# Separable convolution pair with fake quantization: extremes of the first convolution by pairs of steps, single last steps, and loads begun ahead of two stages

## The chip, the cores and the metric

One core of one Trainium2 chip runs the whole program. The metric is the device time of one execution in microseconds (us). The engines are TensorE (PE in the rows; PEld is its weight load), VectorE (DVE), ScalarE (ACT), GpSimd (POOL) and SyncE (SP, which only issues DMAs here); 16 DMA engines move data between HBM and the on-chip memory SBUF.

## What is computed

`x` is 8 images of 128 channels, 192 x 192, float32. Four convolutions follow each other, each on fake-quantized values: depthwise 3x3, pointwise 1x1, ReLU, depthwise 3x3, pointwise 1x1, ReLU, and `x` is added at the end.

```
def fake_quant(x, bits):
    qmax = float(2 ** (bits - 1) - 1)
    scale = jnp.maximum(jnp.max(jnp.abs(x)) / qmax, 1e-08)
    q = jnp.clip(jnp.round(x / scale), -qmax - 1.0, qmax) * scale
    return x + jax.lax.stop_gradient(q - x)
def qconv(x, w, b, groups, pad):
    xq = fake_quant(x, 8)
    wq = fake_quant(w, 4)
    y = jax.lax.conv_general_dilated(xq, wq, ...)
    return y + b[None, :, None, None]
y = qconv(x, w1, b1, groups=C, pad=1)
y = jax.nn.relu(qconv(y, p1, pb1, groups=1, pad=0))
y = qconv(y, w2, b2, groups=C, pad=1)
y = qconv(y, p2, pb2, groups=1, pad=0)
return jax.nn.relu(y) + x
```

The scale of every convolution's input is the largest magnitude of the whole tensor. So no value can be quantized before the last value of the layer before it is known: the program falls into five stages with a reduction between each two.

## The kernel before, in words

An image is worked on in 24 **steps** of 8 rows (`SR`), 12 **pairs** of steps, and 6 **chunks** of 32 rows (`CR`, 4 steps, `SPC`); `x` is loaded in 12 pieces of 16 rows per image (`XE`, 1536 KB each). All large buffers are views of one SBUF tensor, `arena`.

- **Stage 1** (lines 245 to 255, 482 to 496): SP loads `x`, VectorE takes its largest magnitude (line 487).
- **Stage 2**: SP loads `x` again into a ring of six slots (`load2`, line 257, which waits until a slot has been quantized). VectorE quantizes two of every three pieces, ScalarE the third (`quant2`, lines 498 and 743), into an image in SBUF with padded rows; GpSimd copies the border rows between passes of 48 rows (lines 376 to 391); TensorE runs the first depthwise convolution, one step at a time (line 891); ScalarE evacuates each step from PSUM into a stage buffer of three chunks (`evac`, line 735) and stores each full chunk to HBM as `ints1` (`store1`, line 753). VectorE takes, once per chunk, the elementwise maximum and minimum of the chunk's 6144 integers per partition with two running tiles `acc1` (`highest`, `lowest`, lines 514 and 517). Its order of work is written out in `dve_chunk2` (line 520): up to two quantizations, then one chunk's maximum and minimum.
- **Between 2 and 3**: `conv_max` (line 541) folds `acc1` three times by halves (3072, 1536, 768 per partition, line 549) and reduces the rest (line 553); GpSimd combines the partitions (`top_of`, line 366); VectorE works out scale and bias (`scale_of`, line 470). SP waits for all stores of `ints1` and loads the first three chunks for stage 3 (line 302).
- **Stage 3**: `ints1` is loaded, quantized by VectorE and ScalarE (lines 577, 781), multiplied by the first pointwise weights, and only the maximum is kept (lines 584 to 610).
- **Stage 4**: `ints1` is loaded again; per pair of steps VectorE quantizes half a chunk (`quant4`, line 625), TensorE multiplies (line 915), ScalarE applies scale, bias and ReLU (`relu4`, line 808), TensorE runs the second depthwise convolution (line 904), ScalarE and VectorE evacuate (lines 735, 642), and VectorE takes maximum and minimum pair by pair into `acc2` (lines 655, 659). SP stores each chunk as `ints2` (`store2`, line 266). During the last image SP also loads the first five pieces of `x` for stage 5 (`load_x5`, line 316).
- **Between 4 and 5**: `conv_max` again (two folds). After the last convolution step SP loads the sixth piece of `x`, waits for all stores of `ints2` and loads its first three chunks (`load_y2`, lines 337 to 342).
- **Stage 5**: `ints2` is loaded and quantized by VectorE (`quant_y`, line 620), multiplied by the second pointwise weights, scaled by ScalarE (`relu5`, line 839), `x` is added by VectorE (line 704), and ScalarE's queue stores the output.

Each engine's program is its own list in order, and engines meet by semaphores. All of SP's transfers are in one queue (q1), those that ScalarE issues in another (q10). The engines' own code comes from HBM over the queues of kind "instruction", q8 and q14.

Of the kernel before, what the change touches and what calls it, by code (L numbers as in the profile page):

```python
# [5 lines left out]
ALU = mybir.AluOpType  # L6
# [9 lines left out]
NT = 4  # L16
# [9 lines left out]
def separable_convs(nc, x, dw_w, dw_q, dw_b, dw_bq, pw_w, pw_b, eyes, out):  # L26
# [43 lines left out]
    with ExitStack() as ctx:  # L70
# [49 lines left out]
        acc1 = [view(ACC1_AT + k * YW, YW, I16) for k in range(2)]  # L120
# [6 lines left out]
        HW = YW // 2  # L127
# [10 lines left out]
        xring5 = [view(X5_AT + k * XW, XW, F32) for k in range(XS - 1)] + [view(3 * YW, XW, F32)]  # L138
# [97 lines left out]
        def _(sp):  # L236
# [181 lines left out]
        def _(dve):  # L418
# [90 lines left out]
            def highest(i, c, stage, acc, counted, evac, head_evac, first=False):  # L509

                dve.wait_ge(evac, NSTEP * i + (SPC * c + SPC + head_evac))
                if not first:
                    dve.wait_ge(counted, NCH * i + c)
                nc.vector.tensor_tensor(acc[0], stage[c % 3] if first else acc[0], stage[c % 3], ALU.max)  # L514

            def lowest(c, stage, acc, counted, first=False):
                nc.vector.tensor_tensor(acc[1], stage[c % 3] if first else acc[1], stage[c % 3],  # L517
                                        ALU.min).then_inc(counted, 1)

            def dve_chunk2(i, c, first=False, last=False):  # L520
                for q in (2 * c + 3, 2 * c + 4):
                    if q % BPP == 2:
                        continue
                    if q < NQ:
                        quant2(i, q)
                    elif not last:
                        quant2(i + 1, q - NQ)
                highest(i, c, stage1, acc1, p2_stats, p2_evac, HEAD2_EVAC, first and c == 0)
                lowest(c, stage1, acc1, p2_stats, first and c == 0)
# [3 lines left out]
            for c in range(NCH):  # L533
                dve_chunk2(0, c, first=True)
            with dve.Fori(1, NB - 1) as i:
                for c in range(NCH):
                    dve_chunk2(i, c)
            for c in range(NCH):
                dve_chunk2(NB - 1, c, last=True)

            def conv_max(k, v, acc, counted, shift):

                dve.wait_ge(counted, NC if k == 1 else 2 * NC)
                n = acc[0].shape[1] // NT // 2
                both = (ALU.max, ALU.min)
                runs = [a.rearrange("p (g n) -> p g n", g=NT) for a in acc]
                while n >= RUN // 8:
                    for r, op in zip(runs, both):
                        last = nc.vector.tensor_tensor(r[:, :, 0:n], r[:, :, 0:n], r[:, :, n:2 * n], op)
                    link(last)  # L550
                    n //= 2
                for m, op in enumerate(both):
                    last = nc.vector.tensor_reduce(cand[:, m * NT:(m + 1) * NT], runs[m][:, :, 0:2 * n], AX.X, op)
# [57 lines left out]

            scale_of(2)
# [12 lines left out]
            def quant4(i, u):  # L625

                c, h = divmod(u, 2)
                if h == 0:
                    dve.wait_ge(p4_in[c % 3], 16 * (NCH // 3) * i + 16 * (c // 3 + 1))
                if not (isinstance(i, int) and i == 0 and u < 2):  # L630
                    dve.wait_ge(p4_pw, NSTEP * i + (2 * u - 2))
# [399 lines left out]
```

## Time and profile before

| | |
|---|---|
| median of 3 runs (lowest to highest) | 2732.5 us (2730.87 to 2737.52) |
| the profiled execution's own time | 2738.66 us |
| its span, first to last instruction | 2736.9 us |
| busy: PE / DVE / ACT / POOL | 1403.0 (51%) / 1949.8 (71%) / 1413.4 (52%) / 101.8 (4%) us |
| DMA | 972.75 MB, mean 355 GB/s |
| chain that ended last | DMA 53%, PE 21%, ACT 12%, DVE 7%, issue 6% |
| stages 1 to 5 in the span, about | 6 to 365, 365 to 948, 948 to 1216, 1216 to 1868, 1868 to 2737 us |

The chain is followed back from the last instruction, at each step to what released it. "issue" is time in which an engine waited for nothing that the profile shows. All rows below are from this execution, in us from the start of its span. A row of the timeline gives start, duration, engine, line, operation, the operands, how many instructions are merged, and in brackets how long the engine had been idle and what ended that.

### The profile page before, as it was taken

How to read it: one execution, taken by the hardware profiler on the slowest of the kernel's cores; microseconds unless marked ns; L12 is line 12 of the kernel's file. 1: busy time of each engine (PE TensorE's matmuls, PEld its weight loads, DVE VectorE, ACT ScalarE, POOL GpSimd, SP SyncE). 2: the span in 40 equal slices, each digit the busy share in tenths (PEclk: the TensorE clock that was granted, in tenths of full speed). 3: DMA queues.
4: the chain of work that ended last, by engine and by line, in shares of the span. 5: the costliest groups of instructions: out<-in, count | busy, mean ns of one | idle time of the engine just before them, and what ended most of it. 6: DMA issues, size and time to landing. Idle time of an engine off the chain costs nothing.

```text
span 2736.9 us, 106712 instructions
## 1 busy us (share of the span) xinstructions
PE 1403.0 (51%) x48482; PEld 826.6 (30%) x48482; DVE 1949.8 (71%) x1471; ACT 1413.4 (52%) x995; POOL 101.8 (4%) x175
## 2 busy tenths in 40 slices
PE   0000048777777577777888888872322322322232
PEld 0000036555555322225555555551101100110010
DVE  8999969777786799977888888886444444444444
ACT  0000037666666488877888888873333333333332
POOL 0000011111110000000000000000000000000000
PEclk9999999999998799999999999996556565555655
DMA  9999979999999488876888888897999999999999
GB/s 395 425 425 425 425 322 413 427 408 405 408 404 399 174 287 289 287 265 179 246 246 248 246 245 249 247 296 305 430 430 429 429 430 430 429 430 429 430 429 403
DMA packets 147632, 972.75 MB, mean 355 GB/s; under 512 B 12944, under 2 KB 13200, under 8 KB 86928
## 3 DMA queue, kind: packets, MB, share of 16 engines
q1 hardware_dynamic: 126864, 745.85, 72.7%
q10 hardware_dynamic: 20736, 226.50, 19.6%
q8 instruction: 16, 0.26, 0.0%
q14 instruction: 16, 0.13, 0.0%
HBM read 670.31 MB, written 301.99 MB: 355 GB/s over the span
## 4 chain that ended last, share of the span: by engine, by line
DMA 53%; PE 21%; ACT 12%; DVE 7%; issue 6%; SPq 1%; DVEq 0%; ACTq 0%; POOL 0%
DMA arena<-x 26%; DMA arena<-ints 24%; PE psum L904 14%; ACT arena L735 8%; DVE arena L704 3%; PE psum L891 2%; DMA out<-arena 2%; DVE col L487 2%; PE psum L949 2%; ACT arena L787 2%; ACT arena L749 2%; PE psum L944 2%; PE psum L945 2%; DVE arena L577 0%; PE psum L915 0%
## 5 line engine op out<-in xcount | busy, mean ns | idle before, releaser
L915 PE MATMUL psum<-arena,pw_mat 128*128 128x384 f16 x1536 | 402.6, 403 | 652.1 <-DVE arena L620 553.9
L891 PE MATMUL psum<-arena,diag_pair 32*64 32x384 f16 x18432 | 432.2, 342 | 487.3 <-DVE arena L505 377.2
L735 ACT ACTIVATE arena<-psum 128x1536 int16<-128x1536 f32 (+1 forms) x384 | 492.3, 1289 | 256.1 <-PE psum L891 136.2
L847 ACT ACTIVATE arena<-psum,col 128x1536 f32<-128x1536 f32 x192 | 301.2, 1628 | 563.8 <-PE psum L915 503.6
L891 PEld LDWEIGHTS psum<-arena,diag_pair 32*64 32x64 f16 x18432 | 303.1, 110 | 616.2 <-issue 410.2
L904 PE MATMUL psum<-arena,diag 32*32 32x384 f16 x27648 | 367.5, 328 | 92.0 <-ACT arena L735 79.5
L915 PEld LDWEIGHTS psum<-arena,pw_mat 128*128 128x128 f16 x1536 | 144.7, 113 | 876.7 <-issue 708.8
L620 DVE TENSOR_SCALAR arena<-arena,col 128x6144 int16<-128x6144 int16 x48 | 90.2, 1880 | 440.5 <-DMA arena<-ints 440.5
L904 PEld LDWEIGHTS psum<-arena,diag 32*32 32x32 f16 x27648 | 302.4, 88 | 183.8 <-issue 163.5
L487 DVE TENSOR_REDUCE col<-arena 128x1 f32<-128x3072 f32 x96 | 321.8, 3353 | 29.6 <-DMA arena<-x 29.1
L704 DVE TENSOR_TENSOR arena<-arena 128x3072 f32<-128x3072 f32 x96 | 317.9, 3352 | 14.3 <-ACT arena L847 14.3
L817 ACT ACTIVATE arena<-psum,col 128x1536 int16<-128x1536 f32 x192 | 312.8, 1629 | 11.1 <-PE psum L915 11.0
L749 ACT ACTIVATE arena<-arena,col 128x3072 int16<-128x3072 f32 x32 | 94.2, 2944 | 419.3 <-DVEq L495 357.3
L655 DVE TENSOR_TENSOR arena<-arena 128x3072 int16<-128x3072 int16 x96 | 168.8, 1759 | 64.5 <-ACT arena L735 64.5
L505 DVE TENSOR_SCALAR arena<-arena,col 128x3072 int16<-128x3072 f32 x64 | 117.1, 1831 | 131.9 <-PE psum L891 105.5
L584 DVE CUSTOM_DVE_ANT_0 arena<-psum,arena 128x1024 f32<-128x1024 f32 x144 | 173.0, 1222 | 1.9 <-issue 1.8
L659 DVE TENSOR_TENSOR arena<-arena 128x3072 int16<-128x3072 int16 x96 | 167.9, 1748 | 0.0
L514 DVE TENSOR_TENSOR arena<-arena 128x6144 int16<-128x6144 int16 x48 | 160.8, 3349 | 8.0 <-ACT arena L735 8.0
L517 DVE TENSOR_TENSOR arena<-arena 128x6144 int16<-128x6144 int16 x48 | 162.0, 3375 | 0.0
L787 ACT ACTIVATE arena<-psum 128x1024 f32<-128x1024 f32 x144 | 141.9, 1020 | 32.1 <-DVE ymax L584 21.4
L642 DVE TENSOR_SCALAR arena<-psum 128x384 int16<-128x384 f32 x192 | 107.1, 558 | 51.3 <-PE psum L904 50.5
L944 PE MATMUL psum<-arena,pw_mat 128*128 128x512 f16 x288 | 110.8, 385 | 58.8 <-ACT arena L787 31.6
(81 smaller groups left out, 705.5 us busy)
## 6 DMA issues: line engine op xcount, KB each, us to landing
arena<-x SPq DMA_DIRECT2D x282, 1536.0 KB, 29.2
arena<-ints SPq DMA_DIRECT2D x144, 1536.0 KB, 10.8
out<-arena ACTq DMA_DIRECT2D x96, 1536.0 KB, 14.6
ints<-arena ACTq DMA_DIRECT2D x48, 1536.0 KB, 11.8
ints<-arena SPq DMA_DIRECT2D x192, 384.0 KB, 6.0
pww<-pw_w SPq DMA_DIRECT2D x1, 128.0 KB, 2.1
eye_sb<-eyes SPq DMA_DIRECT2D x1, 80.0 KB, 2.0
dwwq<-dw_q SPq DMA_DIRECT2D x1, 45.0 KB, 2.1
```

Of the source, the lines that this page charges most:

```text
L487: nc.vector.tensor_reduce(xmax[:, k:k + 1], xring[k], AX.X, ALU.max, apply_absolute_value=True).then_inc(p1_reduced, 1)
L584: nc.vector.tensor_tensor_reduce(out=pw_diff[w % 2], in0=psum[:, 4 + 2 * (w % 2):6 + 2 * (w % 2), :].rearrange("p k n -> p (k n)"), in1=pw ...
L655: nc.vector.tensor_tensor(high, pair_of_stage(u) if first else high, pair_of_stage(u), ALU.max)
L659: nc.vector.tensor_tensor(low, pair_of_stage(u) if first else low, pair_of_stage(u), ALU.min).then_inc(p4_stats, 1)
L704: nc.vector.tensor_tensor(yout[q % 4], yout[q % 4], xring5[q % XS], ALU.add).then_inc(p5_sum, 1)
L735: nc.scalar.activation(dst, psum[:, bank:bank + banks, 0:TE], ACT.Copy, scale=BITS_ONE).then_inc(evacuated, 1)
L787: nc.scalar.activation(pw_diff[w % 2], psum[:, 2 * (w % 2):2 * (w % 2) + 2, :].rearrange("p k n -> p (k n)"), ACT.Relu).then_inc(p3_evac, 1)
L817: nc.scalar.activation(dst, src, ACT.Relu, bias=rbias2, scale=rscale2).then_inc(p4_relu, 1)
L847: nc.scalar.activation(dst, src, ACT.Relu, bias=obias, scale=oscale).then_inc(p5_relu, 1)
L891: last = nc.tensor.matmul(dst.rearrange("p (r w) -> p r w", w=W), diag_pair[i * QUAD:(i + 1) * QUAD, 3 * m + kw, :], four_apart(img1_f16, ...
L904: last = nc.tensor.matmul(dst.rearrange("p (r w) -> p r w", w=W), diag[i * QUAD:(i + 1) * QUAD, tap, :], four_apart(img2_f16, i, k * SR + ...
L915: last = nc.tensor.matmul(psum[:, bank + j, 0:TE], pw_mat[:, v, :], src, start=True, stop=True)
```

## The change

It has four parts. (a) In stage 2 VectorE takes maximum and minimum per pair of steps, one pair later than before relative to the evacuation, into an `acc1` of half the size; the order of its work is written anew in `dve_pair2`, with a quantization ahead of each pair's extremes. (b) In both convolutions the last pair of the last image is not taken as a pair: the running tiles are folded once, and the last two steps are compared one at a time (`single_steps`); `conv_max` then has one fold left. (c) At the start of stage 4 the first `quant4` is issued before the scale of the next layer is awaited, and ScalarE gives TensorE leave for the first product before it waits for that scale. (d) At the end of stage 4 the three first loads of `ints2` (of image 0, stored long before) are issued ahead of the last chunk's store; the sixth slot of `x` gets memory of its own, and `relu5` gets a wait for the stores whose buffers it overwrites.

```diff
-        acc1 = [view(ACC1_AT + k * YW, YW, I16) for k in range(2)]
+        HW = YW // 2
+        acc1 = [view(ACC1_AT + k * HW, HW, I16) for k in range(2)]
...
-        xring5 = [view(X5_AT + k * XW, XW, F32) for k in range(XS - 1)] + [view(3 * YW, XW, F32)]
+        xring5 = [view(X5_AT + k * XW, XW, F32) for k in range(XS)]
...
+                if last and c == NCH - 1:
+                    for d in range(3):
+                        sp.wait_ge(p4_quant, 2 * NCH * (NB - 1) + 2 * (NCH - 3 + d) + 2)
+                        sp.wait_ge(p4_stored[d], 64)
+                        load_y2(ints2, 0, d)
                 store2(i, c)
-                if last and c < XS - 1:
+                if last:
                     load_x5(0, c)
...
-            sp.wait_ge(p4_conv, NS)
-            load_x5(0, XS - 1)
             for k in range(3):
                 sp.wait_ge(p4_stored[k], 64 * (NC // 3))
-            for c in range(3):
-                load_y2(ints2, 0, c)
...
+            def pair_of(stage, u):
+                c, h = divmod(u, 2)
+                return stage[c % 3].rearrange("p (g n) -> p g n", g=NT)[:, :, 2 * h * TE:(2 * h + 2) * TE]
+            def single_steps(pairs, counted, evacs, head_evac, stage, acc):
+                dve.wait_ge(counted, pairs)
+                high, low = (a.rearrange("p (g n) -> p g n", g=NT) for a in acc)
+                nc.vector.tensor_tensor(high[:, :, 0:TE], high[:, :, 0:TE], high[:, :, TE:2 * TE], ALU.max)
+                nc.vector.tensor_tensor(low[:, :, 0:TE], low[:, :, 0:TE], low[:, :, TE:2 * TE],
+                                        ALU.min).then_inc(counted, 1)
+                for s in range(2):
+                    for evac in evacs:
+                        dve.wait_ge(evac, NS - 1 + s + head_evac)
+                    dve.wait_ge(counted, pairs + 1 + s)
+                    step = stage[(NCH - 1) % 3].rearrange("p (g t n) -> p g t n", g=NT, t=SPC)[:, :, SPC - 2 + s, :]
+                    nc.vector.tensor_tensor(high[:, :, 0:TE], high[:, :, 0:TE], step, ALU.max)
+                    nc.vector.tensor_tensor(low[:, :, 0:TE], low[:, :, 0:TE], step, ALU.min).then_inc(counted, 1)
+            def extremes2(i, u, first=False):
+                dve.wait_ge(p2_evac, NSTEP * i + (2 * u + 2 + HEAD2_EVAC))
+                if not first:
+                    dve.wait_ge(p2_stats, NPAIR * i + u)
...
+            def dve_pair2(i, u, first=False, last=False):
+                q = u + BPP - 1
+                if u and q % BPP != BPP - 1 and q < NQ:
+                    quant2(i, q)
+                if u:
+                    extremes2(i, u - 1, first and u == 1)
+                elif not first:
+                    extremes2(i - 1, NPAIR - 1)
+                if q >= NQ and not last:
+                    quant2(i + 1, q - NQ)
...
+            single_steps(NPAIR * NB - 1, p2_stats, [p2_evac], HEAD2_EVAC, stage1, acc1)
             def conv_max(k, v, acc, counted, shift):
-                dve.wait_ge(counted, NC if k == 1 else 2 * NC)
-                n = acc[0].shape[1] // NT // 2
+                dve.wait_ge(counted, NPAIR * NB + 2)
+                n = TE // 2
-                while n >= RUN // 8:
-                    for r, op in zip(runs, both):
-                        last = nc.vector.tensor_tensor(r[:, :, 0:n], r[:, :, 0:n], r[:, :, n:2 * n], op)
-                    link(last)
-                    n //= 2
+                for r, op in zip(runs, both):
+                    last = nc.vector.tensor_tensor(r[:, :, 0:n], r[:, :, 0:n], r[:, :, n:2 * n], op)
+                link(last)
...
+            quant4(0, 0)
             scale_of(2)
...
-            quant4(0, 0)
             for u in range(NPAIR):
                 dve_pair4(0, u, first=True)
...
             dve_evac4(NB - 1, NSTEP - 1)
-            highest4(NB - 1, NPAIR - 1)
-            lowest4(NPAIR - 1)
+            single_steps(NPAIR * NB - 1, p4_stats, [p4_evac_act, p4_evac_dve], HEAD4_EVAC, stage2, acc2)
...
+            act.sem_inc(p4_relu, HEAD4_RELU)
             act.wait_ge(scale_ready, 2)
-            act.sem_inc(p4_relu, HEAD4_RELU)
...
+                if first and r == 0 and q < 3:
+                    act.wait_ge(p4_stored[q], 64 * (NC // 3))
```

How the instructions stand. First VectorE in the loop over images of stage 2, at the end of an image (before: lines 505, 514, 517 are a quantization, a chunk's maximum and its minimum):

```order
L504 REGISTER_ALU [waits p2_in4]
L505 TENSOR_SCALAR arena<-arena,col 128x16x192 [waits p2_conv]
L511 REGISTER_ALU
L513 REGISTER_ALU [waits p2_evac]
L514 TENSOR_TENSOR arena<-arena 128x6144 [waits p2_stats]
L517 TENSOR_TENSOR arena<-arena 128x6144
L502 ISA
L504 ISA [waits p2_in0]
L505 TENSOR_SCALAR arena<-arena,col 128x16x192 [waits p2_conv]
```

The same place in the change (line 506 is the quantization, 538 and 539 a pair's maximum and minimum):

```order
L535 REGISTER_ALU [waits p2_evac]
L538 TENSOR_TENSOR arena<-arena 128x3072 [waits p2_stats]
L539 TENSOR_TENSOR arena<-arena 128x3072
L503 ISA
L505 ISA [waits p2_in0]
L506 TENSOR_SCALAR arena<-arena,col 128x16x192 [waits p2_conv]
L533 REGISTER_ALU
L535 REGISTER_ALU [waits p2_evac]
L538 TENSOR_TENSOR arena<-arena 128x3072 [waits p2_stats]
L539 TENSOR_TENSOR arena<-arena 128x3072
L505 REGISTER_ALU [waits p2_in1]
L506 TENSOR_SCALAR arena<-arena,col 128x16x192 [waits p2_conv]
```

A pair's extremes now stand between the two first quantizations of the next image, where before one chunk's stood. Next, VectorE at the end of stage 2, from the last full pair to the first reduction, in the change (lines 520 and 521 fold the tiles, 528 and 529 compare one step, 571 is the fold that `conv_max` keeps):

```order
L538 TENSOR_TENSOR arena<-arena 128x3072 [waits p2_stats,p2_evac]
L539 TENSOR_TENSOR arena<-arena 128x3072
L520 TENSOR_TENSOR arena<-arena 128x4x384 [waits p2_stats]
L521 TENSOR_TENSOR arena<-arena 128x4x384
L528 TENSOR_TENSOR arena<-arena 128x4x384 [waits p2_stats,p2_evac]
L529 TENSOR_TENSOR arena<-arena 128x4x384
L528 TENSOR_TENSOR arena<-arena 128x4x384 [waits p2_stats,p2_evac]
L529 TENSOR_TENSOR arena<-arena 128x4x384
L571 TENSOR_TENSOR arena<-arena 128x4x192 [waits p2_stats]
L571 TENSOR_TENSOR arena<-arena 128x4x192
L574 TENSOR_REDUCE col<-arena 128x4 [waits dve_chain]
```

Before, two operations of 6144 and three double folds stood there; the end of stage 4 has the same new rows behind its last evacuation. Last, SP at the end of stage 4, before (line 272 is the store of a chunk, 317 a piece of `x`, 296 a chunk of `ints2`):

```order
L272 DMA ints2<-arena 32x4x1536 [waits p4_evac_dve,p4_evac_act]
L272 DMA ints2<-arena 32x4x1536 x3
L317 DMA arena<-x 128x3072 [waits p4_conv]
L296 DMA arena<-ints2 128x6144 [waits p4_stored2,p4_stored1,p4_stored0]
L296 DMA arena<-ints2 128x6144 x2
```

And in the change:

```order
L296 DMA arena<-ints2 128x6144 [waits p4_stored0,p4_quant]
L296 DMA arena<-ints2 128x6144 [waits p4_stored1,p4_quant]
L296 DMA arena<-ints2 128x6144 [waits p4_stored2,p4_quant]
L272 DMA ints2<-arena 32x4x1536 [waits p4_evac_dve,p4_evac_act]
L272 DMA ints2<-arena 32x4x1536 x3
L317 DMA arena<-x 128x3072
```

The three loads moved ahead of the last store and no longer wait for it.

## Rows read from the trace of the kernel before

**Rows 1.** Stretch: busy PE, PEld, DVE, ACT, POOL; PEclk, DMA share, GB/s.

```profile
440.00:890.00 450.00, 347.30 (x14784) 243.37 (x14767) 342.90 (x128) 290.94 (x180) 54.47 (x51) 0.91 0.99 410
...
960.00:1200.00 240.00, 187.29 (x792) 68.85 (x790) 218.34 (x446) 212.44 (x177) 0.00 (x0) 1.00 0.83 290
...
1900.00:2700.00 800.00, 226.68 (x712) 79.09 (x712) 367.91 (x131) 279.50 (x179) 0.00 (x0) 0.57 1.01 429
```

**Rows 2.** DMA view of 890 to 915 us, rate in 40 equal slices.

```profile
GB/s 256 59 20 39 20 20 20 39 20 20 20 39 315 334 609 315 334 609 20 20 20 20 39 20 20 256 374 315 570 374 315 315 39 20 20 20 39 20 39 20
```

**Rows 3.** Waits within 455 to 930 us: total, times, longest.

```profile
ACT arena L749 <- DMA arena<-x: 62.0, 17, 7.0
...
PE psum L891 <- DVE arena L505: 15.1, 9, 3.8
...
PE psum L891 <- POOL arena L382: 9.5, 7, 1.4
```

**Rows 4.** Groups by line and shape: busy us, mean ns | idle before.

```profile
L655 DVE TENSOR_TENSOR arena<-arena 128x3072 int16<-128x3072 int16 x96 | 168.8, 1759 | 64.5 <-ACT arena L735 64.5
...
L517 DVE TENSOR_TENSOR arena<-arena 128x6144 int16<-128x6144 int16 x48 | 162.0, 3375 | 0.0
...
L549 DVE TENSOR_TENSOR arena<-arena 128x1536 int16<-128x1536 int16 x4 | 3.7, 956 | 0.1
...
L549 DVE TENSOR_TENSOR arena<-arena 128x768 int16<-128x768 int16 x4 | 2.1, 554 | 0.1
```

**Rows 5.** Timeline of the end of stage 2.

```profile
924.72 1.45 ACT L735 ACTIVATE arena<-psum 128x1536 int16<-128x1536 f32 x1 [0.51 <-PE psum L891]
...
928.66 1.45 ACT L735 ACTIVATE arena<-psum 128x1536 int16<-128x1536 f32 x1 [0.52 <-PE psum L891]
...
936.80 6.35 DVE L549 TENSOR_TENSOR arena<-arena 128x3072 int16<-128x3072 int16 x6
943.19 1.81 DVE L553 TENSOR_REDUCE col<-arena 128x4 f32<-128x768 int16 x2
...
948.45 1.35 DVE L577 TENSOR_SCALAR arena<-arena,col 128x4096 int16<-128x4096 int16 x1
```

**Rows 6.** First load of stage 3, issued at 935.36 us: KB, us to landing.

```profile
arena<-ints SPq DMA_DIRECT2D x1, 1536.0 KB, 6.4
```

**Rows 7.** Timeline of the start of stage 4.

```profile
1215.58 0.15 DVE L610 TENSOR_SCALAR col<-col 128x1 f32<-128x1 f32 x1
...
1216.21 0.15 DVE L472 TENSOR_SCALAR col<-col 128x1 f32<-128x1 f32 x1 [0.48 <-POOL col L368]
...
1217.73 2.07 DVE L633 TENSOR_SCALAR arena<-arena,col 128x3072 int16<-128x3072 int16 x2
...
1220.45 1.63 ACT L817 ACTIVATE arena<-psum,col 128x1536 int16<-128x1536 f32 x1 [7.15 <-PE psum L915]
```

**Rows 8.** Timeline of the end of stage 4.

```profile
1849.93 0.51 PE L904 MATMUL psum<-arena,diag 32*32 32x384 f16 x4 [5.77 <-issue]
...
1855.29 0.83 PE L904 MATMUL psum<-arena,diag 32*32 32x384 f16 x21 [0.69 <-issue]
...
1857.34 1.76 DVE L655 TENSOR_TENSOR arena<-arena 128x3072 int16<-128x3072 int16 x1 [0.60 <-ACT arena L735]
...
1868.35 0.27 DVE L698 TENSOR_SCALAR col<-col,pwb 128x1 f32<-128x1 f32 x1
1876.55 1.88 DVE L620 TENSOR_SCALAR arena<-arena,col 128x6144 int16<-128x6144 int16 x1 [7.93 <-DMA arena<-ints]
```

**Rows 9.** DMA queues, 1844.2 to 1847.4 us: packets, MB, share of 16 engines.

```profile
q1 hardware_dynamic: 81, 0.97, 85.1%
```

**Rows 10.** DMA queues in the next tenth of a us, 1847.4 to 1847.5.

```profile
q8 instruction: 1, 0.02, 55.4%
```

**Rows 11.** Timeline of TensorE at the start of stage 2.

```profile
378.00 2.82 PE L891 MATMUL psum<-arena,diag_pair 32*64 32x384 f16 x128 [2.40 <-issue]
...
383.85 5.34 PE L891 MATMUL psum<-arena,diag_pair 32*64 32x384 f16 x127 [3.02 <-issue]
```

More of the change, by code:

```diff
@@ L520, in dve_chunk2 @@
[L520 to L529, printed above, removed]
+            def pair_of(stage, u):
+                c, h = divmod(u, 2)
+                return stage[c % 3].rearrange("p (g n) -> p g n", g=NT)[:, :, 2 * h * TE:(2 * h + 2) * TE]
@@ new lines, in extremes2 @@
+            def extremes2(i, u, first=False):
+                dve.wait_ge(p2_evac, NSTEP * i + (2 * u + 2 + HEAD2_EVAC))
+                if not first:
+                    dve.wait_ge(p2_stats, NPAIR * i + u)
+                high, low = (a.rearrange("p (g n) -> p g n", g=NT) for a in acc1)
+                pair = pair_of(stage1, u)
+                nc.vector.tensor_tensor(high, pair if first else high, pair, ALU.max)
+                nc.vector.tensor_tensor(low, pair if first else low, pair, ALU.min).then_inc(p2_stats, 1)
@@ L531, in _ @@
+            def dve_pair2(i, u, first=False, last=False):
[8 more added lines that the diff above has]
+                    quant2(i + 1, q - NQ)
             quant2(0, 0)
             quant2(0, 1)
-            for c in range(NCH):
-                dve_chunk2(0, c, first=True)
+            for u in range(NPAIR):
+                dve_pair2(0, u, first=True)
@@ L535, in _ @@
             with dve.Fori(1, NB - 1) as i:
[L536 to L539, printed above, removed]
+                for u in range(NPAIR):
+                    dve_pair2(i, u)
+            for u in range(NPAIR):
+                dve_pair2(NB - 1, u, last=True)
+            single_steps(NPAIR * NB - 1, p2_stats, [p2_evac], HEAD2_EVAC, stage1, acc1)
             def conv_max(k, v, acc, counted, shift):
-                dve.wait_ge(counted, NC if k == 1 else 2 * NC)
-                n = acc[0].shape[1] // NT // 2
+                dve.wait_ge(counted, NPAIR * NB + 2)
+                n = TE // 2
@@ L552, in conv_max @@
+                link(last)
                 for m, op in enumerate(both):
-                    last = nc.vector.tensor_reduce(cand[:, m * NT:(m + 1) * NT], runs[m][:, :, 0:2 * n], AX.X, op)
+                    last = nc.vector.tensor_reduce(cand[:, m * NT:(m + 1) * NT], runs[m][:, :, 0:n], AX.X, op)
                 link(last)
@@ L610, in _, with quant4 @@
             nc.vector.tensor_scalar(part[:, 2:3], ytop, 0.0, None, ALU.max).then_inc(part_ready, 1)
+            def quant4(i, u):
+                c, h = divmod(u, 2)
+                if h == 0:
+                    dve.wait_ge(p4_in[c % 3], 16 * (NCH // 3) * i + 16 * (c // 3 + 1))
+                if not (isinstance(i, int) and i == 0 and u < 2):
+                    dve.wait_ge(p4_pw, NSTEP * i + (2 * u - 2))
+                src = yring[c % 3].rearrange("p (j n) -> p j n", j=NT)[:, :, 2 * h * TE:(2 * h + 2) * TE]
+                nc.vector.tensor_scalar(half_int[h].rearrange("p (j n) -> p j n", j=NT), src, requant[:, 1:2], rbias1,
+                                        ALU.mult, ALU.add).then_inc(p4_quant, 1)
+            quant4(0, 0)
             scale_of(2)
```

28 lines of the change are left out of this document (4 added, 24 removed).

## The prediction

> **What bounds the kernel now.** I read the busy times by stage first. In stage 2 the DMA engines are busy 0.99 of the time, no compute engine over 0.77 of it (347.30 us of 450); in stage 5 it is 1.01, at 429 GB/s; stage 3 lies with VectorE, 218.34 us of 240, and DMA at 0.83 [rows 1]. So a saving inside stage 2 or 5 counts only if it makes a transfer end earlier, while at the seams between stages, where the next stage waits for one number, every microsecond counts.
>
> For stage 2 I then looked at its last transfers. From 890 to 915 us the rate falls again and again to 20 GB/s [rows 2]. All 16 engines together make 429, or 27 each [rows 1], so one engine is still working while 15 wait. I take it to be one and the same engine that lags, that paces the stage from its first third on, and that VectorE cannot hurry. The waits agree: ScalarE stands 62.0 us in 17 waits for pieces of `x`, TensorE only 15.1 us for VectorE's quantization [rows 3].
>
> Then the timelines of the three seams. Stage 2 ends in VectorE: the last evacuation ends at 930.11 (928.66 + 1.45), the folds start at 936.80, the reduction at 943.19, and stage 3 begins with the quantization at 948.45 [rows 5]. At the start of stage 4, VectorE hands its number to GpSimd at 1215.73, resumes at 1216.21, quantizes at 1217.73, and ScalarE can begin at 1220.45 [rows 7]. At the end of stage 4 the scale is ready at 1868.62 (1868.35 + 0.27), but the first quantization of stage 5 starts at 1876.55, after 7.93 us of waiting for `ints` [rows 8].
>
> **The change, part by part.** *Extremes by pairs in stage 2.* A pair's operation takes 1.759 us, a chunk's 3.375 [rows 4]. So 192 small ones cost 192 x 1.759 - 96 x 3.375 = 13.7 us more of VectorE in all, over 8 images 1.7 us each. VectorE is busy 342.90 of 450 us [rows 1], so the lagging DMA engine covers it, and I count nothing; without that cover it is at most +13.7, plus what waits behind it (second rival). Below nothing: shorter operations let quantizations start earlier (first rival).
>
> *End of stage 2.* The pair before the last can start when step 22 of 24 is evacuated, at 926.17 (924.72 + 1.45) [rows 5]. From there VectorE has two pair operations, six of 1536 elements (fold, step, step) and two of 768: 2 x 1.759 + 6 x 0.956 + 2 x 0.554 = 10.36 us [rows 4], so the reduction starts at 936.5 in place of 943.19 [rows 5]. The last comparison would begin at about 933.5, after the last evacuation at 930.11, so no evacuation is in the way. Gain 6.7 us. Behind the reduction nothing changes, and the quantization would come at 941.8. Is its data there? The first load of stage 3 is issued at 935.36 and lands 6.4 us later, at 941.8 [rows 6]: just in time, and what is late next. So 6.7 is also about the most that this seam can give. Stage 3 is not bound by DMA, stage 4 still less, so the whole shift is kept.
>
> *Start of stage 4.* The first quantization takes 1.04 us (2.07 for two) and now runs from 1215.73, beside GpSimd's 0.48 us, until 1216.8 [rows 7]. TensorE's product and the start of ScalarE took 1220.45 - 1218.77 = 1.68 us after it, so ScalarE can begin at 1218.45. The scale takes VectorE 1.52 us (1216.21 to 1217.73) and is ready at 1218.3, just before. Gain 2.0 us. If GpSimd cannot run beside the quantization and follows it, it is 1.0.
>
> *End of stage 4.* The statistics gain nothing here. The fold and both steps stand behind VectorE's own last evacuation: 6 x 0.956 + 2 x 0.554 in place of two pair operations, two of 1536 and two of 768, or 6.8 us against 6.5, less the 0.60 us that the first of them waited for ScalarE [rows 4, 8]. The loads are the gain: three of 1536 KB at 429 GB/s need 11.0 us [rows 1, 6] and would be issued at about 1842, so they have landed by 1860, and the quantization can follow the scale: 7.93 us earlier [rows 8]. Nothing is lost later: in both kernels three chunks and six pieces of `x` are there when stage 5 begins, and its next loads wait for its first products. The last chunk's store now stands behind 11 us of loads; `relu5` needs it only two pieces later. The other added waits ask for stores of chunks 3 and 4, or of image 0, long done.
>
> But the loads fill DMA engines that stood idle, and TensorE is fetching code there. It stopped twice for no reason that the profile shows, 5.77 and 0.69 us [rows 8]. In the last 3.2 us of the long stop only loads and stores moved [rows 9], then a packet of instructions [rows 10], and work went on 2.5 us later: TensorE waited for its code behind a transfer. The short stop fell into an idle moment of the DMA, which the new loads fill. What it will cost there is not in the trace; bounds are 0 (the fetch slips in at once) and 11.0 us (it waits for all three loads). Three stops beside loads of the same size are the nearest rows: 5.77, 2.40 and 3.02 [rows 8, 11]. Less 0.69 they make +5.1, +1.7 and +2.3; I take the mean, 3.0. This seam gains 7.9 - 3.0 = 4.9 us.
>
> The Trainium skill, page "DMA: Bandwidth & Descriptors", section "Queues, rings and completion order", says that a DMA engine takes its queues in turn and changes only after a whole packet. A load gives each engine eight rows, so by that rule, with an estimated packet per load, the fetch would wait for one load at most, 0 to 3.7 us, 1.8 in the middle, and the sum below would be 14.8.
>
> **Sum.** 6.7 + 2.0 + 4.9 = 13.6 us. The profiled execution took 2738.66 us, so it would take 2725.1; that execution was 6.2 above the median of the runs, 2732.5, and 1.1 above the slowest of them. On the median: 2732.5 - 13.6 = **2718.9 us**, 0.5% less. About 0.3%, 8.2 us, is what a measurement of this kernel can tell from no change.
>
> **Rivals.** *Stage 2 gets shorter too* (0.12). If the ring of six slots paces it rather than one DMA engine, the quantizations that no longer stand behind 6.7 us of extremes help. TensorE waited 15.1 us for VectorE and 9.5 for GpSimd's border copy [rows 3]; halved with the operations, that is 12.3 us more: 2706.6. Against it: DMA busy 0.99 [rows 1].
>
> *The seam between images gets longer* (0.07, the slower side). The second quantization of the next image now stands behind a pair's extremes that must wait for step 22; TensorE's second step of that image needs it. The price is 2 x 1.759 = 3.5 us at 7 seams, 24.6 us: 2732.5 - 13.6 + 24.6 = 2743.5. It decides if at the seam VectorE is later than the data: ScalarE now waits on average 3.6 us for `x` (62.0 in 17) [rows 3], which just covers it, and before, the first quantization stood behind a whole chunk's 6.7 us. The Trainium skill, page "VectorE: DVE Perf Modes", section on the TRN2 errata, speaks against part (a): each operation pays a fixed cost, so many small tiles pay it many times. The trace agrees: 0.14 us for each operation that is split [rows 4]; by that rule alone the time would be 13.7 us more, 2732.6.
>
> *TensorE's code waits for the whole backlog* (0.13): 11.0 in place of 3.0, so the last seam loses 3.1 us and the sum is 5.6: 2726.9. For it: in those 3.2 us nothing of the code moved while q1 had work [rows 9]. Against: at the start of stage 2 the stops were shorter with more in the queue [rows 11].
>
> *The loads land early, and something else is late in their place at stage 5* (0.08), say the code of an engine: 8.7 remain, 2723.8. That the loads don't move ahead is excluded by their order.
>
> **How the numbers follow.** The forecast has 0.60, and reaches from 2715.9 (no cost of the code, 16.6 us) to about 2723 (1.0 at the start of stage 4, 5.1 for the code: 10.5 us, and a us of the runs' spread). The range takes in the whole backlog, 2726.9, with that spread above it, and reaches towards the first rival below: 2709 to 2728. Left out are the longer seam and most of the shorter stage 2. Faster by over 0.3% means under 2724.3: 0.57 of the forecast, the first rival's 0.12, half of the last one and a little of the backlog, 0.74. Within 0.3%: 0.20. Slower: 0.06.
>
> **What would show it.** Right: stage 2's last evacuation at 930 as before, within 2 us; the reduction 6.4 us behind it and the first quantization of stage 3 within a us of its data's landing; ScalarE's first row of stage 4 about 2.8 us after VectorE's last maximum of stage 3 (4.7 before); no wait for `ints` ahead of stage 5's first quantization; TensorE's two stops near the end of stage 4 together about 9.5 us (6.5 before). Wrong: a last evacuation of stage 2 that moves by 5 us or more either way (first or second rival); a stop of TensorE of over 10 us there (backlog); VectorE idle for several us after the scale of stage 5 (last rival).

## The result, and the profile after

| | before | the change |
|---|---|---|
| median of 8 runs (lowest to highest) | 2735.02 us (2730.87 to 2741.98) | 2725.81 us (2723.07 to 2729.64) |
| the profiled execution's own time | 2738.66 us | 2723.95 us |

The ratio is 0.9971, 95% interval 0.996 to 0.9982: 9.2 us by the medians, 4.9 to 10.9 by the interval, against 13.6 forecast. The two profiled executions lie 14.7 apart. The three runs of before that were shown had a median of 2732.5; with five more it is 2735.02.

In the changed kernel's trace each seam looks much as the prediction said. The end of stage 2, in its timeline (start, duration, engine, line), to be held against [rows 5]:

```profile
913.40 2.95 ACT L763 ACTIVATE arena<-arena,col 128x3072 int16<-128x3072 f32 x1 [5.54 <-DMA arena<-x]
...
917.73 10.93 PE L907 MATMUL psum<-arena,diag_pair 32*64 32x384 f16 x384 [6.55 <-ACT arena L749]
...
928.75 1.45 ACT L749 ACTIVATE arena<-psum 128x1536 int16<-128x1536 f32 x1 [0.52 <-PE psum L907]
...
929.76 0.96 DVE L520 TENSOR_TENSOR arena<-arena 128x1536 int16<-128x1536 int16 x1
...
935.48 1.03 DVE L571 TENSOR_TENSOR arena<-arena 128x768 int16<-128x768 int16 x2
936.55 1.81 DVE L574 TENSOR_REDUCE col<-arena 128x4 f32<-128x768 int16 x2
...
941.95 1.35 DVE L598 TENSOR_SCALAR arena<-arena,col 128x4096 int16<-128x4096 int16 x1 [0.18 <-DMA arena<-ints]
```

The last evacuation ends at 930.20 (930.11 before), the reduction starts 6.35 us behind it (13.08 before), and stage 3 waits 0.18 us for its data. The start of stage 4, the same view, against [rows 7]:

```profile
1207.94 0.15 DVE L631 TENSOR_SCALAR col<-col 128x1 f32<-128x1 f32 x1
1208.02 1.07 DVE L641 TENSOR_SCALAR arena<-arena,col 128x3072 int16<-128x3072 int16 x1
1208.19 1.11 POOL L369 PARTITION_ALL_REDUCE col<-col  x1 [267.86 <-DVE col L631]
...
1209.33 0.15 DVE L473 TENSOR_SCALAR col<-col 128x1 f32<-128x1 f32 x1 [0.24 <-POOL col L369]
...
1211.11 1.63 ACT L831 ACTIVATE arena<-psum,col 128x1536 int16<-128x1536 f32 x1 [5.45 <-DVE col L480]
```

From VectorE's last maximum to ScalarE's first row it is 3.02 us (1211.11 - 1208.09), 4.72 before. GpSimd's reduction takes 1.11 us beside the quantization, so VectorE resumes 0.8 later than forecast. In before it stood alone and took 0.35:

```profile
1215.82 0.35 POOL L368 PARTITION_ALL_REDUCE col<-col  x1 [268.84 <-DVE col L610]
```

The end of stage 4, against [rows 8]:

```profile
1840.74 0.51 PE L920 MATMUL psum<-arena,diag 32*32 32x384 f16 x4 [5.22 <-issue]
...
1848.58 0.78 PE L920 MATMUL psum<-arena,diag 32*32 32x384 f16 x21 [3.17 <-issue]
...
1861.34 0.26 DVE L712 TENSOR_SCALAR col<-col,pwb 128x1 f32<-128x1 f32 x1
1861.52 1.87 DVE L653 TENSOR_SCALAR arena<-arena,col 128x6144 int16<-128x6144 int16 x1
```

No wait for `ints` is left, and TensorE's two stops make 8.39 us (6.46 before). Nothing here says where a third of the forecast went.

### The profile page after: what moved, and what is told of

It is laid out like the page before. It is cut to its first block, busy times and chain, and to the rows that moved or that the text cites. A ratio compares the mean times of both kernels' runs of the same rounds, so it can differ in the third digit from the quotient of the medians.

```text
span 2722.2 us, 106903 instructions
## 1 busy us (share of the span) xinstructions
PE 1402.0 (52%) x48482; PEld 821.4 (30%) x48482; DVE 1959.0 (72%) x1569; ACT 1412.8 (52%) x995; POOL 129.4 (5%) x175
## 4 chain that ended last, share of the span: by engine, by line
DMA 53%; PE 21%; ACT 12%; issue 7%; DVE 7%; SPq 0%; DVEq 0%; ACTq 0%; POOL 0%; POOLq 0%
DMA arena<-x 27%; DMA arena<-ints 24%; PE psum L920 13%; ACT arena L749 8%; DVE arena L718 3%; PE psum L907 2%; DMA out<-arena 2%; DVE col L488 2%; ACT arena L801 2%; ACT arena L763 2%; PE psum L965 2%; PE psum L960 1%; PE psum L961 1%; PE psum L931 1%; DVE arena L598 1%
## 5 line engine op out<-in xcount | busy, mean ns | idle before, releaser
L673 DVE TENSOR_TENSOR arena<-arena 128x3072 int16<-128x3072 int16 x95 | 167.1, 1759 | 63.9 <-ACT arena L749 63.9
L538 DVE TENSOR_TENSOR arena<-arena 128x3072 int16<-128x3072 int16 x95 | 166.5, 1753 | 40.0 <-ACT arena L749 38.6
L539 DVE TENSOR_TENSOR arena<-arena 128x3072 int16<-128x3072 int16 x95 | 169.8, 1788 | 0.0
L677 DVE TENSOR_TENSOR arena<-arena 128x3072 int16<-128x3072 int16 x95 | 166.1, 1748 | 0.0
```

Source lines behind the costliest of these rows:

```text
L539: nc.vector.tensor_tensor(low, pair if first else low, pair, ALU.min).then_inc(p2_stats, 1)
L673: nc.vector.tensor_tensor(high, pair_of(stage2, u) if first else high, pair_of(stage2, u), ALU.max)
```

## The experiments

Before was run again beside each set of kernels and stood at 2735.1 to 2735.5 each time; what a kernel gains is told against the before of its set. Brackets behind a time hold its ratio to that before, or the ratio's 95% interval, or both.

**The parts alone.** e1 is before with (a) and the first convolution's part of (b); e2 with (a) alone; e3 with (d); e4 with (c).

```diff
 e2
-            single_steps(NPAIR * NB - 1, p2_stats, [p2_evac], HEAD2_EVAC, stage1, acc1)
+            extremes2(NB - 1, NPAIR - 1)
...
-            SINGLE = (1,)
+            SINGLE = ()
 e4
+            quant4(0, 0)
             scale_of(2)
...
-            act.wait_ge(scale_ready, 2)
             act.sem_inc(p4_relu, HEAD4_RELU)
+            act.wait_ge(scale_ready, 2)
```

(e2's lines against e1: the last pair is taken as a pair, and `conv_max` keeps two folds; e3 is the change's diff of SP, of the sixth slot and of `relu5`.)

e1: 

> Before, with the extremes of the first convolution by pairs and its last two steps by themselves; the second convolution's end, the codes of stage 4 and the loads of stage 5 are as before. Theory of the forecast (every term is right, and the shortfall lies in which executions were shown): 6.7 us faster than before, about 2728.3 against 2735.0, and in the trace the reduction at the end of stage 2 starts 6.4 us behind the last evacuation. Rival A (the extremes by pairs lengthen stage 2 by the 4.4 us that are missing from the whole change): 2.3 us faster. Rival B (the loads ahead of stage 5 cost TensorE more of its code on average than in the one profile): 6.7 us faster, since this kernel has none of them.

e2: 

> Before, with the extremes of the first convolution by pairs alone: the last pair is taken as a pair, and the running tiles of half the size need two folds (1536 and 768 elements) in place of three. By the rows of before the last pair would be done 930.11 + 2 x 1.759 = 933.63, the folds 2 x 0.956 + 2 x 0.554 = 3.02 later: the reduction starts at 936.65, 6.54 us ahead of before. So the forecast's theory expects 6.5 us faster, and that the single steps of e1 add only 0.1 us to it. Rival A (pairs lengthen stage 2 by 4.4 us): 2.1 us faster. If the single steps carry the gain instead: nearer to 0 than to 6.5.

e3: 

> Before, with the first three loads of stage 5 ahead of the last store, the sixth piece of x in memory of its own and ScalarE's wait for the stores, and nothing else of the change. Theory of the forecast: 7.9 us of the wait for ints go and TensorE's code costs 3.0 us more, so 4.9 us faster (6.0 by the two stops as the profile after shows them, 8.39 us together against 6.46). Rival B (the code costs 4.4 us more than that on average): 0.5 us faster, and in its trace the two stops of TensorE at the end of stage 4 together over 12 us. Rival A: 4.9 us faster.

e4: 

> Before, with the first quantization of stage 4 ahead of the wait for the scale, and ScalarE's leave for TensorE ahead of it, alone. Theory of the forecast: 2.0 us faster (1.7 by the profile after, where GpSimd's reduction beside the quantization took 1.11 us in place of 0.35). All rivals: the same. From VectorE's last maximum of stage 3 to ScalarE's first row of stage 4 it should be 2.8 to 3.2 us, 4.9 before.

| | median us | under before | ratio, 95% interval |
|---|---|---|---|
| e1 | 2732.06 | 3.2 | 0.9988 (0.9979 to 0.9998) |
| e2 | 2732.81 | 2.4 | 0.9991 (0.9982 to 1.0) |
| e3 | 2728.63 | 6.6 | 0.9974 (0.9963 to 0.9985) |
| e4 | 2733.90 | 1.3 | 0.9995 (0.9986 to 1.0005) |

e3 gave what was forecast, within its interval, and rival B (the code costs more) falls. e4's interval takes in no gain at all; what it gains is read from its trace, where ScalarE's first row comes 3.01 us behind VectorE's last maximum (1214.50 - 1211.49), as in the change. e1 and e2 gave less than half of their 6.7 and 6.5, as rival A expected (2.3 and 2.1), and the single steps bring nothing that shows: by their rows 0.1 us. So the shortfall is in stage 2. e3 and e4 have stage 2 as before, and there lies the surprise. e4's timeline of the same place:

```profile
905.84 0.34 ACTq L755 DMA_DIRECT2D ints<-arena  x1
...
909.86 2.95 ACT L749 ACTIVATE arena<-arena,col 128x3072 int16<-128x3072 f32 x1 [0.81 <-PE psum L891]
...
914.20 9.54 PE L891 MATMUL psum<-arena,diag_pair 32*64 32x384 f16 x384 [2.47 <-ACT arena L735]
...
938.35 1.81 DVE L553 TENSOR_REDUCE col<-arena 128x4 f32<-128x768 int16 x2
```

Its last piece of `x` was there at 909.75, 4.6 us earlier than in the profile of before, and its last evacuation ended at 925.27, not 930.11. The profiled execution of before had been a late one. The table has the same places in other traces; the landings are read from the DMA completions. Chunk 3 is the one that ScalarE stores after step 16 of the last image. Stage 1 ends at 365.1 to 365.6 in all of them. f1, r1, h4, f2 and r2 follow below; the last two take pairs only from chunk 4 of the last image on, so their landings belong to chunks.

| stage 2 with | trace | chunk 3 stored from | last piece lands | last evacuation ends | reduction starts |
|---|---|---|---|---|---|
| chunks | before | 905.30 | 914.37 | 930.11 | 943.19 |
| | e3 | 906.83 | 910.98 | 926.37 | 939.46 |
| | e4 | 905.84 | 909.75 | 925.27 | 938.35 |
| | f1 | 906.50 | 908.26 | 923.52 | 936.60 |
| chunks, then pairs | f2 | 909.44 | 916.20 | 932.40 | 938.82 |
| | r2 | 907.58 | 911.23 | 926.85 | 936.35 |
| pairs | the change | 904.41 | 913.29 | 930.20 | 936.55 |
| | e1 | 905.86 | 914.73 | 931.35 | 937.70 |
| | e2 | 904.51 | 914.11 | 930.29 | 936.71 |
| | r1 | 904.51 | 913.40 | 930.22 | 936.57 |
| | h4 | 904.22 | 913.91 | 930.10 | 936.45 |

The reduction comes at 939.40 on average in the four with chunks and at 936.80 in the five with pairs: 2.6 us, about what e1 and e2 gained, not 6.7. The four spread over 6.6 us, so I estimate that the 2.6 is good to some 1.5 us.

**Theory S against chance.** Between the store of chunk 3 and the landing of the last piece lie 8.9 us in the change and 3.9 in e4. In the change this is the DMA view from 909.5 to 913.2 us:

```profile
GB/s 0 0 0 0 133 0 0 0 0 133 0 0 0 0 0 133 0 0 0 0 0 133 0 0 0 133 0 0 0 0 133 0 0 0 0 133 0 0 0 0
DMA packets 8, 0.09 MB, mean 23 GB/s; under 512 B 1, under 2 KB 1, under 8 KB 1
...
q10 hardware_dynamic: 4, 0.05, 3.2%
q1 hardware_dynamic: 4, 0.04, 2.6%
```

At 23 GB/s, about a sixteenth of 429, this is the one DMA engine that lags. It moves one piece of 12 KB every half us, 4 of the store (q10) and 3 of the load (q1; the fourth packet there is the small one that ends it). By their starts, 909.35, 909.88, 910.38, 910.91, 911.44, 911.90 and 912.36 us, store and load take turns. So the engine for which ScalarE and, behind it, TensorE wait spends half its time on a store that nobody needs before stage 3. The Trainium skill, page "DMA: Bandwidth & Descriptors", section "Queues, rings and completion order", says that an engine takes its queues in turn, a packet at a time, typically of 9 to 17 descriptors; the trace agrees on the turns, but here a turn is a single piece.

Theory S: with pairs more of the last stores gets ahead of the last loads, and the loads end later. The start of chunk 3's store alone does not decide it: e1's and e4's start together (905.86 and 905.84), and their last pieces land 5.0 us apart. An estimate of the price from the rows above: a store of 1536 KB is 128 pieces of 12 KB, 8 of them for each of 16 engines, so at half a us a piece it holds up the loads on the lagging engine by up to 4 us, two stores by up to 8. Chance is the other reading: executions differ, and every term of the forecast holds.

Four kernels try this. f1 takes the pairs out of the change, f3 holds two stores back (`act_step2`, with ScalarE's last image outside its loop), f4 gives before VectorE's extra work without moving anything, f2 uses pairs for the last two chunks alone.

```diff
 f3
+                if held and k == NSTEP - PASS1:
+                    for c in held:
+                        store1(i, c)
...
-                    if k:
+                    if k and k // SPC - 1 not in held:
                         store1(i, k // SPC - 1)
...
-            with act.Fori(1, NB) as i:
+            with act.Fori(1, NB - 1) as i:
...
+            for k in range(NSTEP):
+                act_step2(NB - 1, k, held=(2, 3))
 f4
-                nc.vector.tensor_tensor(acc[0], stage[c % 3] if first else acc[0], stage[c % 3], ALU.max)
+                for r, t in halves(acc[0], stage[c % 3]):
+                    nc.vector.tensor_tensor(r, t if first else r, t, ALU.max)
...
 f2
+            for r, op in zip(halves, ops):
+                last_op = nc.vector.tensor_tensor(r[:, :, 0:2 * TE], r[:, :, 0:2 * TE], r[:, :, 2 * TE:4 * TE], op)
...
+            for j in range(4):
...
+                for r, op in zip(halves, ops):
+                    last_op = nc.vector.tensor_tensor(r[:, :, 0:2 * TE], r[:, :, 0:2 * TE], pair, op)
```

f1: 

> The change without its parts (a) and (b): codes of stage 4 and loads of stage 5 as in the change, extremes by chunks and both ends as before. If the parts add up, 6.6 + 1.3 = 7.9 us faster than before as e3 and e4 measured, about 2727.3. Theory S (with pairs the last stores of ints1 get ahead of the last loads of x, and stage 2 ends about 4 us later): within 1.5 us of the whole change, and the last piece of x lands at 910 to 911 us. Theory C (the terms of the forecast are right, and executions differ by chance): 5 us or more slower than the whole change.

f2: 

> f1 with the extremes of the first convolution by chunks up to the fourth chunk of the last image, then one fold of the running tiles (3072 elements), then the last four pairs of steps as pairs, then folds of 1536 and 768. The end of stage 2 costs VectorE what it costs in e2 (the reduction 6.4 us behind the last evacuation), but the seven images before have no pairs. Theory S with VectorE's pairs all through the stage as the cause: the last piece lands at 910 to 911, and the time is 7.9 + 6.5 = 14.4 us under before, about 2720.8, 4 to 5 under the whole change. Theory C: the same as the whole change within 1.5 us.

f3: 

> The whole change, with ScalarE's stores of chunks 2 and 3 of the last image in stage 2 issued only after it has quantized the last piece of x (before: after steps 12 and 16). Theory S: the last piece then lands by 909 in place of 913.3, TensorE's stop before its last steps shrinks from 6.6 to about 2, and the time is 4 to 5 us under the whole change, about 2721. Theory C, or if the loads are late for another reason than these stores: the same time as the whole change, the last piece still at 913 or later.

f4: 

> Before, with each maximum and each minimum of a chunk in stage 2 taken as two operations of 3072 elements in the same place (192 of 1.76 us in place of 96 of 3.375, 13.7 us more of VectorE), the order of its quantizations and the end of the stage as before. If VectorE's own time in the stage is what delays it (half of theory S): about 4 us slower than before, the last piece of x at 913 or later. If the order of quantizations and extremes is what delays it, or nothing does (theory C): the same as before within 1 us, plus 0.3 for the last chunk's two more operations.

f1 took 2726.30 us (0.9975, 0.9962 to 0.9988): as much as the whole change, so by the medians (a) and (b) together bring 0.5 there, with intervals of the two kernels that overlap almost whole. f3 took 2718.15 (0.9948, 0.9931 to 0.9965), 7.7 under the change. Its timeline and its DMA view from 903.9 to 907.4:

```profile
907.71 0.82 ACTq L769 DMA_DIRECT2D ints<-arena  x2
...
913.27 8.07 PE L914 MATMUL psum<-arena,diag_pair 32*64 32x384 f16 x384 [1.53 <-ACT arena L749]
...
921.41 1.45 ACT L749 ACTIVATE arena<-psum 128x1536 int16<-128x1536 f32 x1 [0.52 <-PE psum L914]
...
929.41 1.81 DVE L574 TENSOR_REDUCE col<-arena 128x4 f32<-128x768 int16 x2
```

```profile
DMA packets 7, 0.07 MB, mean 21 GB/s; under 512 B 1, under 2 KB 1, under 8 KB 1
...
q1 hardware_dynamic: 7, 0.07, 5.0%
```

Only loads move on the lagging engine: 6 pieces of 12 KB in 3.5 us, where the change moved 3 in 3.7. The last piece lands at 907.50, and TensorE stops 1.53 us in place of 6.55. The two stores are issued 0.2 us behind that landing, 1.2 ahead of the quantization itself, so what was tried is holding them until the landing.

f4 settles nothing: 2739.87, 4.8 above before, with runs from 2728 to 2754 (ratio 1.0014, 0.9999 to 1.003). Its trace, of a run of 2754.21, shows that it changed more than VectorE's time: up to 905 us seven of GpSimd's copies of border rows took 8.47 us each or a little more (at most 3.47 in before), TensorE stood 63.9 us for the copies of one line from 400 to 905 us (6.3 in before), and the last evacuation came at 947.88.

f2 took 2723.69 (0.9953, 0.9939 to 0.9967), neither what S nor what chance expected; so it was run again (r2), beside the change (r1), f2 with held stores (g1) and before with held stores (g2).

```diff
 g2
-            with act.Fori(1, NB) as i:
+            with act.Fori(1, NB - 1) as i:
                 for k in range(NSTEP):
                     act_step2(i, k)
+            for k in range(NSTEP):
+                act_step2(NB - 1, k, held=(2, 3))
```

(`act_step2` itself as in f3.)

g1: 

> f2 (pairs only for the last two chunks of stage 2) with the stores of chunks 2 and 3 of the last image held back as in f3. With the stores held, the last piece of x lands by 908 in both, so what is left between this kernel and f3 is what pairs all through the stage cost by VectorE's own time. If they cost about 4 us: 2714, 4 under f3's 2718.2. If the last stores were all of it: 2718 like f3, within 1.5.

g2: 

> Before, with nothing but the stores of chunks 2 and 3 of the last image of stage 2 held back until ScalarE has quantized the last piece of x. If the last stores delay the last loads in kernels with chunks as often as in kernels with pairs (the landings of before, e3, e4, f1 and f2 lie between 908.3 and 916.2): 5 to 7.7 us faster than before, as f3 is faster than the change. If that is a matter of kernels with pairs alone: 3 us or less.

r1: 

> The change once more, beside the others. By the first runs 9.2 us faster than before; by the sum of the forecast 13.6. In its trace the last piece of x lands at 913 to 915 if pairs fix that place, anywhere between 908 and 916 if it is chance; the three seams as in its first trace (6.4 us from the last evacuation to the reduction, 2.9 from GpSimd's reduction to ScalarE's first row of stage 4, no wait for ints).

r2: 

> f2 once more, since its five runs spread from 2717.9 to 2726.8. If pairs all through stage 2 cost 4 us: 4 us or more under the change beside it. If the late landing is chance in every kernel: within 1.5 us of the change.

r1 took 2725.15 (0.9964), and its last piece landed at 913.40, as in the first trace of the change. g2 took 2731.88, only 3.6 under before (0.9985, 0.9976 to 0.9994): by the medians chunks suffer from those stores half as much as pairs. r2 took 2723.30 (0.9954, 0.9941 to 0.9968), about 2 under the change. g1 took 2722.93 (0.9951, 0.9938 to 0.9965), nearly 5 over f3 and so neither of the two times expected. The reason stands in g1's timeline of VectorE:

```profile
913.76 3.35 DVE L518 TENSOR_TENSOR arena<-arena 128x6144 int16<-128x6144 int16 x1
917.15 3.43 DVE L546 TENSOR_TENSOR arena<-arena 128x3072 int16<-128x3072 int16 x2
920.68 14.02 DVE L554 TENSOR_TENSOR arena<-arena 128x3072 int16<-128x3072 int16 x8
934.73 2.89 DVE L565 TENSOR_TENSOR arena<-arena 128x1536 int16<-128x1536 int16 x4
937.66 1.81 DVE L569 TENSOR_REDUCE col<-arena 128x4 f32<-128x768 int16 x2
```

No row waits: with the last evacuation at 925.92, VectorE is late itself, since a whole chunk and the large fold stand ahead of the four pairs, and the reduction comes 11.74 us behind, where f3's comes 6.55 behind. Pairs that start only two chunks before the end leave most of the gain.

**Which store, and what pairs bring then.**

```diff
 h1
-                act_step2(NB - 1, k, held=(2, 3))
+                act_step2(NB - 1, k, held=(3,))
 h4
-                act_step2(NB - 1, k, held=(2, 3))
+                act_step2(NB - 1, k, held=())
```

(h1 and h4 against f3; h2 is f1 with f3's lines; h3 is f3.)

h1: 

> The change with the store of chunk 3 of the last image alone held back until ScalarE has quantized the last piece of x; chunk 2 is stored when it is full. If the store of chunk 3 is the one that gets ahead of the last load (in the change it starts 8.9 us ahead of the landing): the last piece lands at about 909 in place of 913.3, and the time is about 4 us under the change, 2721.5. If chunk 2's is as much to blame: about 2 under the change or less, and the rest with both held.

h2: 

> f1 (codes and loads of the change, extremes by chunks as before) with both stores held back as in f3. If the last stores are what ate the gain of pairs: this kernel is 6 to 6.7 us slower than f3 and h3, about 2724.5, in place of the 0.5 between f1 and the change, and in its trace stage 2's last evacuation lies within 1.5 us of theirs, the reduction 13.1 behind it. If pairs cost the stage something else as well: 3 us or less slower than h3.

h3: 

> f3 once more: 2718 if its median holds, 17 us under before and 7.5 under the change; the last evacuation of stage 2 at about 923. If the runs of f3 at 2727 to 2732 are as frequent as the others: 2722 or more.

h4: 

> Control: the change with ScalarE's last image of stage 2 outside its loop as in f3, and every store where the change has it. If holding the stores is the cause in f3: the time of the change, 2725.5 within 1.5, the last piece of x at 913 or later. If the code outside the loop is: 2718.

h4 took 2725.37 (0.9965, 0.9952 to 0.9978), the change's time: it is the holding, not the code outside the loop. h1 took 2721.38 (0.9957, 0.9941 to 0.9974), 4.0 under h4, the time expected if chunk 3's store is the one; but in its trace the last piece still came at 911.86 and not at 909. How the two stores share the blame is open.

h2 took 2724.67 (0.9963, 0.995 to 0.9976) and h3 2716.99 (0.9928, 0.9915 to 0.9941), so pairs now bring 7.7 us where without held stores they brought 0.5. h3's interval overlaps neither h2's nor h4's, all three from one set. h2 is only 1.6 under f1, so with chunks the holding brings 1.6 to 3.6. h2's timeline beside f3's:

```profile
906.08 0.82 ACTq L756 DMA_DIRECT2D ints<-arena  x2
...
911.65 8.07 PE L901 MATMUL psum<-arena,diag_pair 32*64 32x384 f16 x384 [1.58 <-ACT arena L736]
...
934.31 1.81 DVE L554 TENSOR_REDUCE col<-arena 128x4 f32<-128x768 int16 x2
```

Its last evacuation ends at 921.23, f3's at 922.86; its reduction stands 13.08 behind, f3's 6.55. With the stores held, chunks and pairs end the stage nearly alike, and the seam's gain shows. f3 and h3 beat both kernels: 17 and 18 us under before by the medians, 10 to 23 by their intervals. The medians of all kernels that have (c) and the loads of (d), in us:

| extremes of stage 2 | stores as before | stores of chunks 2 and 3 held |
|---|---|---|
| chunks | f1 2726.30 | h2 2724.67 |
| chunks, then pairs | f2 2723.69, r2 2723.30 | g1 2722.93 |
| pairs | the change 2725.81, r1 2725.15, h4 2725.37 | f3 2718.15, h3 2716.99 |

Two more things stay open. Some executions with held stores take longer: three of f3's ten runs took 2727 to 2732, and h3's trace comes from one of 2726.5, in which stage 2 was already 10 us behind f3 at step 160 of 192 and ended at 933.29. And why more of the last stores gets ahead of the loads with pairs was not tried alone. On the whole chunk 3's store starts earlier with them (904.2 to 905.9, chunks 905.3 to 909.4); that this comes from quantizations that no longer stand behind a whole chunk's extremes is argued from the order, not shown.

## Why the prediction missed

*End of stage 2: 6.7 forecast, 2.6 by the traces, 0.5 to 3.2 by the runs.* This is the term that failed. The working on VectorE's tail was right to 0.1 us (6.35 against 6.4). The step that failed is "gain 6.7 us", taken from a last evacuation at 930.11 that the pairs were to leave in place. With pairs it does end at 930.1 to 931.4, in all five traces; but with chunks it ends so late only in the trace that was shown and in f2's (932.40), and at 923.5 to 926.9 in the four others. Counting "nothing" for the pairs ahead of it, because the lagging DMA engine covers them, failed with it. I had seen that one DMA engine paces the end of the stage [rows 2] and concluded that VectorE cannot hurry it. What is done around it can hinder it: a store that runs beside the last loads takes every second turn on that engine. That these stores ate the gain is shown by h2, h3 and h4; how pairs bring more of them in front is not.

*Start of stage 4: 2.0 forecast, 1.7.* GpSimd ran beside the quantization, but 0.8 us longer.

*End of stage 4: 4.9 forecast, 5.1.* TensorE's two stops make 7.8 to 9.5 us in the twelve traces with the early loads and 5.1 to 7.3 in the six without. The code cost 2.5 on average where I took 3.0. Nearly all of that is in the second stop, 3.25 against 0.97 on average, as the idle moment that the loads fill let expect; the first is 5.40 against 5.17. The wait for `ints`, 7.2 to 8.1 and 7.6 on average, is gone in all. The estimate from the Trainium skill's page "DMA: Bandwidth & Descriptors", 1.8, was 0.7 too low, mine 0.5 too high. By its runs e3 gained 6.6.

*Sum.* 2.6 + 1.7 + 5.1 = 9.4 us; measured 9.2, and 10.3 in r1. The predicted 2718.9 is 6.9 under the measured median: 4.4 by the size of the change, 2.5 because three runs had put before too low.

*The rivals.* The backlog (11 us of code) is excluded by the stops, the late start of stage 5 by a quantization that begins at once. The seam between images did not get longer: after step 184 of 192 the change is 0.9 us ahead of before. The first rival, a shorter stage 2, had the wrong sign: with pairs the stage's last evacuation comes later on average. That quantizations which start earlier moved the stores is argued, not shown.

Most of the signs named in advance came about as forecast in the trace, and the time was still off. That the last evacuation lay at "930 as before" was a coincidence: the trace of before came from a late execution, and pairs moved the change's to the same place.

## What to carry to other kernels

A seam's gain must be taken against the typical end of the stage before it, not against one execution's: look at the same row in traces of kernels that differ elsewhere. Where loads on the critical path share DMA engines with stores that nobody waits for, hold the last stores back until the last load has landed. Here that was worth 7.7 us with pairs, by two moved issues, and 1.6 to 3.6 with chunks, and it made another change pay.

## What was not expected of the hardware

A wait for data cost TensorE twice: the wait itself, and slower work behind it. Busy times of stretches (PE, PEld, DVE, ACT, POOL; then the granted clock, DMA share, GB/s), of the change from 908 us, and of f3:

```profile
908.00:916.00 8.00, 2.76 (x128) 1.65 (x112) 7.64 (x5) 2.60 (x1) 0.00 (x0) 0.84 0.16 65
916.00:924.00 8.00, 6.27 (x168) 3.92 (x176) 3.43 (x2) 4.47 (x4) 0.23 (x3) 0.52 0.17 72
```

```profile
908.00:916.00 8.00, 6.47 (x320) 4.86 (x312) 7.79 (x6) 6.96 (x5) 1.08 (x4) 1.00 0.93 390
916.00:924.00 8.00, 5.34 (x264) 3.85 (x248) 7.86 (x6) 5.39 (x4) 0.00 (x0) 1.00 0.54 224
```

After the stop of 6.55 us the clock was 0.52 from 916 to 924 us, about the lower level (1.2 of 2.4 GHz), and the last four steps took 10.93 us; after one of 1.53 it stayed at 1.00, and they took 8.07. In all six traces with a stop of 1.5 to 1.6 us there they took 8.06 or 8.07; in the twelve with stops of 2.2 to 7.6 us, 9.4 to 10.9.

GpSimd's copies of border rows take longer beside VectorE's extremes. One of the two lines of copies from 390 to 905 us, in the change and in before:

```profile
L390 POOL COPY arena<-arena 128x192 int16<-128x192 int16 x23 | 40.0, 1741 | 414.4 <-PE psum L907 350.5 <-DVE arena L506 63.9
```

```profile
L389 POOL COPY arena<-arena 128x192 int16<-128x192 int16 x23 | 31.9, 1389 | 425.6 <-DVE arena L505 312.9 <-PE psum L891 112.7
```

With pairs a copy of this line takes 1.74 us, about the length of a pair's operation; before it took 0.35 or 3.34, the latter about that of a chunk's. In f4, where operations of a pair's size follow each other four at a time, some took 8.47. The Trainium skill, page "SBUF — State Buffer", section "Who interferes with whom", says that a VectorE instruction with two inputs in SBUF contends with a GpSimd instruction that reads SBUF; the trace agrees.
